# The second tile of a set is accumulated first, and TensorE's last product of the next set waits for that tile only

## The diff under test

In `add_set` VectorE waits for all seven products of the set, and then adds second tile, first tile (first expert), second tile, first tile (second expert). Before, it began with the first tile after six products. A new semaphore `set_rear` counts the third addition, with which the second tile is finished. TensorE's last product of the next set waits for `set_rear` instead of `set_added`, which still counts the fourth addition. The semaphore `set_front` goes.

```diff
             def add_set(q, n, scalar, clear=False):
-                dve.wait_ge(set_front, n + 1)
-                add_five(q, 0, 0, scalar, clear).then_inc(set_half, 1)
                 dve.wait_ge(set_done, n + 1)
                 add_five(q, 1, 0, scalar, clear).then_inc(set_half, 1)
+                add_five(q, 0, 0, scalar, clear).then_inc(set_half, 1)
                 dve.wait_ge(set_half, n * 2 + 1)
-                add_five(q, 0, 1, scalar, False)
+                add_five(q, 1, 1, scalar, False).then_inc(set_rear, 1)
                 dve.wait_ge(set_half, n * 2 + 2)
-                add_five(q, 1, 1, scalar, False).then_inc(set_added, 1)
+                add_five(q, 0, 1, scalar, False).then_inc(set_added, 1)
...
                     if j == len(PRODUCTS) - 1 and added is not None:
-                        pe.wait_ge(set_added, added)
+                        pe.wait_ge(set_rear, added)
...
                     last = nc.tensor.matmul(dst, lo, vh, start=False, stop=True)
-                    if j == len(PRODUCTS) - 2:
-                        last.then_inc(set_front, 1)
                 last.then_inc(set_done, 1)
```

More of the change, by code:

```diff
@@ L221, in gnn_ffn @@
         attn_cur_made = sem("attn_cur_made")
-        set_front = sem("set_front")
         set_done = sem("set_done")
         set_half = sem("set_half")
+        set_rear = sem("set_rear")
         set_added = sem("set_added")
```

## The program it belongs to

```python
def _L0_ffn_ref(x, positions, scales, value_weight, out_W, out_b):
    ...
    attn = jax.nn.softmax(interactions, axis=-1)
    out = jnp.einsum('btn,btd,nde->bte', attn, x, value_weight)
    return out @ out_W.T + out_b
x = x + _L0_gnn_ref(_layernorm(x, axis=-1), adj, ...)
x = x + _L0_ffn_ref(_layernorm(x, axis=-1)[None], ...)[0]
```

## Baseline

| | |
|---|---|
| time before, median of 3 runs | 1067.11 us (1066.88 to 1067.73) |
| the profiled execution's own time | 1064.78 us |
| span of the profile | 1063.0 us |
| TensorE (PE) busy | 1023.4 us, 96% |
| VectorE (DVE) busy | 915.2 us, 86% |
| ScalarE (ACT) busy | 358.8 us, 34% |
| GpSimd (POOL) busy | 773.4 us, 73% |
| mean granted TensorE clock, share of full speed | 0.991 |

### Its profile

The page is one execution under the profiler, slowest core; times in us unless marked ns, Lnnn a source line. Parts: engine busy times, 40 slices in busy tenths (PEclk is TensorE's granted clock), DMA queues, the critical chain, the costliest instruction groups (busy, mean ns, idle before and its releaser), DMA issues.

```text
span 1063.0 us, 20514 instructions
## 1 busy us (share of the span) xinstructions
PE 1023.4 (96%) x7183; PEld 944.1 (89%) x7183; DVE 915.2 (86%) x1282; ACT 358.8 (34%) x746; POOL 773.4 (73%) x671
## 2 busy tenths in 40 slices
PE   9988699999999999999999999999999999999997
PEld 7877589999999999999999999999999999999996
DVE  5877778888988898988898888899888899888986
ACT  3577422333322333322333323333323333223322
POOL 3534687877778777778777778777778777788764
PEclk9998999999999999999999999999999999999999
DMA  6410011110111101111101111101111001111001
GB/s 238 159 61 1 21 40 39 39 25 34 39 39 39 39 21 38 39 39 39 39 20 39 39 39 39 39 20 39 39 39 39 28 31 39 39 39 39 20 1 53
DMA packets 23572, 45.65 MB, mean 43 GB/s; under 512 B 1830, under 2 KB 5306, under 8 KB 23556
## 3 DMA queue, kind: packets, MB, share of 16 engines
q1 hardware_dynamic: 23556, 45.44, 14.1%
HBM read 44.05 MB, written 1.39 MB: 43 GB/s over the span
## 4 chain that ended last, share of the span: by engine, by line
PE 71%; DVE 14%; issue 11%; ACT 2%; POOL 1%; DMA 1%; SPq 0%; DVEq 0%; ACTq 0%; POOLq 0%
PE ps L1159 16%; PE ps L1161 15%; PE ps L1160 15%; DVE normed L900 11%; PE ps L1141 7%; PE ps L1142 7%; PE ps L1143 7%; PE ps L1284 1%; PE ps L1106 1%; DMA x_sb<-in_x_dram 1%; PE ps L1108 0%; PE ps L1107 0%; DVE x_sb L948 0%; PE ps L1177 0%; PE ps L1061 0%
## 5 line engine op out<-in xcount | busy, mean ns | idle before, releaser
L900 DVE SCALAR_TENSOR_TENSOR skip<-ps,attn_cur,skip 128x640 f32<-128x640 f32 x496 | 404.2, 877 | 60.4 <-PE ps L1161 60.4
L900 DVE SCALAR_TENSOR_TENSOR normed<-ps,attn_cur,normed 128x640 f32<-128x640 f32 x496 | 399.4, 876 | 37.7 <-PE ps L1161 37.7
L398 POOL TENSOR_TENSOR early<-early,adj_sb 128x512 f32<-128x512 f32 x189 | 232.5, 1231 | 192.8 <-ACT adj_sb L673 192.8
L673 ACT ACTIVATE adj_sb<-ps,attn_cur 128x256 f32<-128x256 f32 x374 | 157.3, 472 | 627.0 <-PE ps L1143 618.5
L1159 PE MATMUL ps<-y_hi,t_hi 128*128 128x256 f32 x896 | 256.8, 287 | 9.9 <-DVE normed L900 6.4
L1159 PE MATMUL ps<-v_hi,t_hi 128*128 128x256 f32 x896 | 255.0, 285 | 7.6 <-DVE normed L900 5.9
L1161 PE MATMUL ps<-y_hi,t_lo 128*128 128x256 f32 x896 | 252.9, 282 | 0.0
L1160 PE MATMUL ps<-y_lo,t_hi 128*128 128x256 f32 x896 | 252.1, 281 | 0.0
L1160 PE MATMUL ps<-v_lo,t_hi 128*128 128x256 f32 x896 | 251.3, 280 | 0.0
L1161 PE MATMUL ps<-v_hi,t_lo 128*128 128x256 f32 x896 | 251.0, 280 | 0.0
L1159 PEld LDWEIGHTS ps<-y_hi,t_hi 128*128 128x128 f32 x896 | 169.6, 189 | 22.3 <-DVE normed L900 12.9
(11 more groups left out here) (149 smaller groups left out, 1372.7 us busy)
## 6 DMA issues: line engine op xcount, KB each, us to landing
v_raw<-_L_ffn_value_weight_dram SPq DMA_DIRECT2D x64, 512.0 KB, 3.6
adj_sb<-in_adj_dram SPq DMA_DIRECT2D x10, 677.0 KB, 4.2
x_sb<-in_x_dram SPq DMA_DIRECT2D x2, 512.0 KB, 5.8
out_dram<-b_rep SPq DMA_DIRECT2D x7, 128.0 KB, 1.7
early<-in_L_gnn_W_comb_dram SPq DMA_DIRECT2D x2, 256.0 KB, 4.4
adj_sb<-in_adj_dram SPq DMA_DIRECT2D x1, 391.4 KB
out_dram<-bias_bc SPq DMA_DIRECT2D x3, 128.0 KB, 1.7
early<-in_L_gnn_W_self_dram SPq DMA_DIRECT2D x1, 256.0 KB, 2.7
```

What stands on the lines that cost most here:

```text
L398: return nc.gpsimd.tensor_tensor(plain_acc[:, t], plain_acc[:, t], scaled[t], ALU.add)
L673: last = nc.scalar.activation(to[:, e].rearrange("p (j c) -> p j c", j=2), src[:, e], ACT.Copy, scale=cols(e))
L900: return nc.vector.scalar_tensor_tensor(a, five_at(q, h, e, r), scalar(r, t, e), a, ALU.mult, ALU.add)
```

## Forecast, written ahead of the run

The prediction took TensorE to set the pace in the steady loop, with one hole per chunk; 1067.1 - 21 (about 62 chunks at 0.34 us) + 0.4 (late start in the tail) gave 1046.5, predicted as 1047 us, range 1042.5 to 1055.

## On the chip

Change in run time: -2.5%.

| | before | after |
|---|---|---|
| time, median | 1066.99 us (1062.15 to 1067.73, 4 runs) | 1039.45 us (1038.45 to 1040.79, 4 runs) |
| ratio to before | | 0.9753, 95% interval 0.9737 to 0.9769 |
| span of the profile | 1063.0 us | 1036.7 us |
| mean granted TensorE clock, share of full speed | 0.991 | 0.989 |

The change is faster by 2.5%: the medians lie 27.5 us apart, the two profiled spans 26.3 us. The forecast was 1047 us with a range of 1042.5 to 1055 us: the direction was right, the size too small.

What follows compares the result with a forecast made beforehand.

Steps and rivals of the forecast that it cites:

- the hole closes: At set 3's last product: released after three additions, it could start at 606.03, 0.11 us before it is wanted.
- nothing new opens: In VectorE's additions: the full set still ends near 606.8, ahead of the next set that overwrites it.
- the size of the hole: At set 3's last product, before the change: due at 606.14, it starts at 606.48, 0.34 us late in each chunk.
- the 21 us: Steady loop: about 62 chunks, each gaining 0.34 us at set 3's last product.
- the slack of 0.11 us: At set 3's last product, after the change: possible start 606.03 (2.52 us after the additions begin), wanted at 606.14.
- its caution: At set 3's last product: loading weights ahead may eat some of the 0.11 us; 0.1 us left per chunk gives 1053 us.
- the tail: End of the kernel, where VectorE ends the work: its later start costs 0.35 us once.

## Review

### Why the prediction was right in direction and too small in size

**The cause.** TensorE paces the loop, and before the change it stood still once in every chunk (two experts, four sets of two tiles, numbered 0 to 3): the last product of set 3 waited for all four additions of set 2. The change lets it go after the third, with which the second tile is done, the only one that reads the PSUM bank where the product goes. The chunk falls from 14.54 to 14.11 us; 62 chunks of 0.436 us are 27.0 us, and start and tail take 0.7 us back, which is the 26.3 us between the two profiled spans (the medians lie 27.5 us apart). That it is the release, and neither the order of the reads by itself nor the later start, is shown by two runs: with the new order and the later start but a wait for all four additions the kernel took 1151.7 us; with VectorE's old early start and a wait for three additions it took 1038.3 us, the same as the change within the noise.

**Right: the hole closes, and nothing new opens.** The forecast let the product start in time, and left VectorE's full set early enough for the next sets. TensorE's recorded waits for the additions of sets 2 and 3 fall from 64 (12.2 us) to 2 (0.7 us), and around the former hole the matmuls start 0.12 us apart.

**Wrong: the size of the hole, 0.34 us instead of 0.44.** The forecast took, in the rows of one chunk, the distance from where the late product's first matmul should have started (606.14) to where it did (606.48). But the second matmul of that product started at 606.70, 0.22 us behind the first, where everywhere else it is 0.12. The weights of the late product were loaded from 606.47 on, with its wait, and not while the matmul before it ran; after the change that load starts 0.09 us ahead of its matmul (577.90 and 577.99). The record puts the matmul's start beside the load's and makes the matmul longer (0.39 us in place of 0.28), so the first start hides 0.10 us that the second shows. 0.44 x 62 is 27.3 us, against the 21 us that the forecast summed: that is the missing 6 us, and it put the time under the range. With 27.3 us the forecast's sum gives 1040.2 us; the 0.8 us between it and the measured time is less than the runs of the kernel before differ among themselves (1062.15 to 1067.73 us). The row with 0.39 us was among the forecast's own. The Trainium skill, "TensorE: Matmul & The Clock Gate", section "Architectural detail: the array is 16× 32×32, not 1× 128×128", says that TensorE can pull a weight load ahead of matmuls in flight. The trace agrees for the stream after the change (the load for the matmul at 577.87 starts at 577.75, with the matmul ahead of it). For the kernel before it shows that the load behind the wait starts only when the fourth addition has ended (606.47 after 606.42).

**Wrong, without harm here: the slack of 0.11 us.** The forecast set the possible start, 2.52 us after the additions begin (606.03), against the wanted start of the matmul (606.14). After the change those 2.52 us are found again, but up to the load (575.38 to 577.90) and not up to its matmul. What has to be in time is the load, and it is already 0.03 us behind the matmul with which it would start if nothing held it (577.87); its own matmul is still on time. So the slack is near nothing: the hole closed with nothing to spare, and that it closed whole was in part luck. With a VectorE copy put ahead of the additions of set 2, which delays them by 0.38 us on average, a chunk became 0.374 us longer and the kernel took 1064.7 us; with 0.11 us of slack the chunk would have grown by 0.27. The forecast saw that the load might eat the slack, but its caution, that 0.1 us might be left per chunk (1053 us), widened the range to the wrong side.

**About right: the tail.** A growth of 0.35 us was forecast for VectorE's later start at the end; the stretch from the last chunk's set 2 additions to the end grew from 23.6 to 24.2 us.

### What to carry to other kernels

When TensorE waits, count the hole to the second matmul behind the wait, or measure how late the weight load starts, and don't stop at the first matmul's recorded start: in the waits looked at here, a load that otherwise ran hidden was exposed. Then split the consumer's work so that the part which shares a bank with the next product comes out first, and release on that part; here the rest ran later for free, as no product of the loop came to wait for it. An order that frees sooner is worth nothing unless the wait is narrowed with it: with the later start, and the wait left as it was, it cost some 86 us here.

### What the runs showed of the hardware that was not expected

A wait cost TensorE about 0.10 us beyond what the recorded start of the first matmul behind it shows, in holes of different length: 0.22 us in place of 0.12 between the first two matmuls, both where the first came 0.34 us late (before) and where it came 0.25 us late (with the additions delayed by a copy).

On VectorE, an addition that waits for the result of the one just before it cost a little more: in the run with the old early start, where the two additions of the second tile are back to back, eight additions took 6.67 us, against 6.44 us with the tiles alternating, 0.12 us for each set. TensorE's pace hid it.
